# Four-layer graph network on eight cores: the last graph's end computed in two halves, and the tasks and loads in another order

## The diff under test

- The last graph's end is done in two halves of 128 nodes. The copy of the sums, the transposes, the division, the copy of the turned result, the projection, the moments, the root and the normalisation are each issued once for each half, into PSUM banks that the halves don't share. Each half has its own store.
- For that graph the addition of the residual on VectorE is gone: TensorE turns `x3T` back into the output bank with a transpose, and the projection accumulates onto it. VectorE reads moments and the final values from PSUM.
- The lists of all five engines are in another order: the loads (the first adjacency ahead of the first weights, the convolution's weights behind two parts of the others, `adj(3)` earlier), and the tasks of TensorE, VectorE, ScalarE and GpSimd throughout. The work of the tasks, and their number, are as before, the products with the idle tile included.

The diff, cut to the new functions, the loads, and the start and end of the lists; the lists between are moved about in the same manner.

```diff
+LAST = BATCH - 1
...
+        last_sums, last_turned, last_out = (score[1], la), (lc, turned), (node, score[0])
...
+            load_adj(0)
+            load_xT(0)
+            load_rows()
             load_consts(0, D, "w0_hom")
-            load_adj(0)
-            load_rows()
-            load_xT(0)
             load_consts(D, START["ident"], "w0_het")
             load_consts(START["ident"], LAYER_START, "front_const")
             load_adjT(0)
             load_xT(1)
             load_adj(1)
+            load_xT(2)
+            load_xT(3)
+            load_x(0)
             load_adj(2)
-            load_x(0)
-            load_xT(2)
+            load_x(1)
             load_adjT(1)
+            load_adj(3)
             load_consts(LAYER_START, SPLIT_START, "layer_const")
-            load_x(1)
-            load_conv2()
             load_adjT(2)
-            load_xT(3)
-            load_x(2)
             load_split(0)
             load_split(1)
+            load_conv2()
+            load_split(2)
+            load_x(2)
             load_x(3)
-            load_adj(3)
-            load_split(2)
             load_adjT(3)
-            for g in range(BATCH):
+            for g in range(LAST):
 
                 sp.wait_ge(ready["result"], T * (g + 1))
                 sp.dma_start(out[g], result[:, g].rearrange("p t d -> p (t d)")).then_inc(ready["stored"], 16)
-            sp.wait_ge(ready["stored"], 16 * BATCH)
+            for t in range(T):
+
+                sp.wait_ge(ready["result"], T * LAST + t + 1)
+                sp.dma_start(out[LAST][:, t * D:(t + 1) * D], result[:, LAST, t]).then_inc(ready["stored"], 16)
+            sp.wait_ge(ready["stored"], 16 * (LAST + T))
...
+            def last_layer_norm(t):
+
+                pool.wait_ge(moments_ready[3], T * LAST + t + 1)
+                pool.tensor_scalar(var_eps[3][:, t:t + 1], moments[3][:, t, 1:2], EPS, None, ALU.add).then_inc(var_eps_ready[3], 1)
+                pool.wait_ge(var_eps_ready[3], BATCH + t)
+                pool.tensor_tensor(rstd[3][:, t:t + 1], var_eps[3][:, t:t + 1], minus_half[:, 0:1], ALU.pow).then_inc(rstd_ready[3], 1)
...
+            def keep_last_sums(t):
+
+                act.wait_ge(ready["pv"], 2 * BATCH)
+                cols = slice(t * P, (t + 1) * P)
+                act.activation(oT[:, :, cols], att[:].rearrange("p (g n) -> p g n", g=2)[:, :, cols], ACT.Copy).then_inc(ready["oT"], 1)
+
+            def keep_last_oT(t):
+                act.wait_ge(ready["o_pT"], BATCH + t)
+                act.activation(oT_all[:, t * P:(t + 1) * P], last_turned[t][:, 0:P], ACT.Copy).then_inc(ready["oT_all"], 1)
...
+            front_het(1)
             front_exp(0)
             front_hom(1)
             degree(2)
-            front_het(1)
             front_gate(1)
-            front_het(2)
+            front_gate(2)
             keep_hT(0)
             front_exp(1)
             hidden(0)
+            front_hom(2)
+            degree(3)
+            split_weights(0)
+            front_het(2)
+            split_weights(1)
+            front_het(3)
+            front_hom(3)
+            keep_x2T(0)
             split_conv2(0)
             split_conv2(1)
-            front_hom(2)
+            messages(0)
             split_conv2(2)
-            split_weights(0)
+            keep_hT(1)
+            conv1_out(0)
             split_conv2(3)
-            split_weights(1)
-            keep_x2T(0)
-            keep_hT(1)
-            degree(3)
-            conv1_out(0)
-            front_gate(2)
-            split_weights(2)
-            front_gate(3)
+            hidden(1)
             squares(0)
             round_factors(0)
-            messages(0)
-            front_het(3)
-            hidden(1)
-            front_exp(2)
+            split_weights(2)
             nearness(0)
...
+            keep_turned(3, 3)
+            keep_oT(2)
+            keep_turned(3, 4)
+            keep_turned(3, 5)
             keep_values(3)
-            keep_turned(3, 3)
-            keep_turned(3, 4)
-            keep_oT(2)
-            keep_turned(3, 5)
             keep_turned(3, 6)
             keep_turned(3, 7)
-            keep_sums(3)
-            keep_oT(3)
+            keep_last_sums(0)
+            keep_last_sums(1)
+            keep_last_oT(0)
+            keep_last_oT(1)
...
+            def divide_last(t):
+
+                dve.wait_ge(ready["o_p"], BATCH + t)
+                by_head = last_sums[t][:, 0:N].rearrange("p (h c) -> p h c", c=ROWS)
+                inverse = inv_sum[:, t * HEADS:(t + 1) * HEADS].rearrange("p (h o) -> p h o", o=1)
+                dve.reciprocal(inverse, by_head[:, :, HD:HD + 1]).then_inc(ready["inv_sum"], 1)
+                dve.wait_ge(ready["inv_sum"], BATCH + t)
+                dve.tensor_tensor(o[:, t].rearrange("p (h d) -> p h d", d=HD), by_head[:, :, 0:HD], inverse.broadcast_to([P, HEADS, HD]),
+                                  ALU.mult).then_inc(ready["o"], 1)
+
+            def finish_last_moments(t):
+                dve.wait_ge(ready["wo_p"], BATCH + t)
+                wait(dve, "result", T * LAST)
+                dve.bn_stats(stats[3][:, t], last_out[t][:, N:N + D]).then_inc(stats_ready[3], 1)
+                dve.wait_ge(stats_ready[3], T * LAST + t + 1)
+                dve.bn_aggr(moments[3][:, t], stats[3][:, t]).then_inc(moments_ready[3], 1)
+
+            def finish_last_norm(t):
+                dve.wait_ge(rstd_ready[3], BATCH + t)
+                dve.tensor_scalar(result[:, LAST, t], last_out[t][:, N:N + D], moments[3][:, t, 0:1], rstd[3][:, t:t + 1],
+                                  ALU.subtract, ALU.mult).then_inc(ready["result"], 1)
...
-            divide(3)
+            divide_last(0)
+            divide_last(1)
             finish_norm(2)
-            finish_sum(3)
-            finish_norm(3)
+            finish_last_moments(0)
+            finish_last_moments(1)
+            finish_last_norm(0)
+            finish_last_norm(1)
...
+            def turn_last_sums(t):
+                pe.wait_ge(ready["oT"], BATCH + t)
+                for g in range(2):
+                    last = pe.transpose(last_sums[t][:, g * P:(g + 1) * P], oT[:, g, t * P:(t + 1) * P], const("ident"))
+                last.then_inc(ready["o_p"], 1)
+
+            def turn_last_o(t):
+                pe.wait_ge(ready["o"], BATCH + t)
+                pe.transpose(last_turned[t][:, 0:P], o[:, t], const("ident")).then_inc(ready["o_pT"], 1)
+
+            def residual_last(t):
+
+                if t == 0:
+                    pe.wait_ge(ready["v_one"], BATCH)
+                else:
+                    pe.wait_ge(ready["shifted"], T * (HEADS * LAST + 5))
+                pe.matmul(last_out[t][:, N:N + D], x3T[:, t * P:(t + 1) * P], const("ident"), is_transpose=True, start=True, stop=True,
+                          skip_group_check=True)
+
+            def project_last(t):
+                pe.wait_ge(ready["oT_all"], BATCH + t)
+                pe.matmul(last_out[t][:, N:N + D], oT_all[:, t * P:(t + 1) * P], const("wo"), start=False, stop=True, skip_group_check=True
+                          ).then_inc(ready["wo_p"], 1)
+
             warm(13)
             warm(1)
             warm(1)
             project_hom(0)
-            project_het(0)
             warm(1)
             warm(1)
+            project_het(0)
             front_aggregate(0)
+            project_het(1)
             project_hom(1)
-            project_het(1)
             warm(1)
             warm(1)
             warm(1)
@@ -1532,147 +1608,147 @@
             project_het(2)
             warm(1)
             front_aggregate(1)
-            warm(1)
             gin_aggregate(0)
+            project_hom(2)
             gin_hidden(0)
             warm(1)
             warm(1)
+            gin_out(0)
+            project_hom(3)
             warm(1)
-            project_hom(2)
-            gin_out(0)
+            warm(1)
+            project_het(3)
             front_aggregate(2)
-            project_het(3)
+            turn_x2(0)
+            prime_score()
             warm(1)
-            turn_x2(0)
-            project_hom(3)
+            message(0)
             gin_aggregate(1)
             embed(0)
-            message(0)
             gin_hidden(1)
...
             scores(3, 0)
             scores(3, 1)
+            values(3)
+            turn_weights(3, 0)
             turn_sums(2)
-            turn_weights(3, 0)
-            values(3)
             turn_weights(3, 1)
             turn_weights(3, 2)
             scores(3, 2)
             scores(3, 3)
             turn_weights(3, 3)
+            turn_o(2)
             turn_weights(3, 4)
-            turn_o(2)
             turn_weights(3, 5)
+            project(2)
             turn_weights(3, 6)
-            project(2)
             turn_weights(3, 7)
             weigh(3, 0)
             weigh(3, 1)
-            turn_sums(3)
-            turn_o(3)
-            project(3)
+            turn_last_sums(0)
```

(229 more changed lines are left out.)

56 lines of the change are left out of this document (26 added, 30 removed).

## The program it belongs to

```python
x = _layernorm(x + L0(x, adj))   # gated: sigmoid gate, adj @ (x @ theta) scaled by degree**-0.5, elu
x = _layernorm(x + L1(x, adj))   # (1 + eps) x + adj @ x, then two dense layers with relu
x = _layernorm(x + L2(x))        # two convolutions over the nodes (17 taps), exp(-distance) messages, a GRU cell
x = _layernorm(x + L3(x, adj, adj))

def L3(h, edge, adj_mask, W_q, W_k, W_v, W_e, W_o):   # 8 heads of 16 features
    q, k, v = heads(h @ W_q.T), heads(h @ W_k.T), heads(h @ W_v.T)
    scores = einsum('bhid,bhjd->bhij', q, k) / sqrt(16) + edge * W_e
    scores = where(adj_mask, scores, -inf)
    out = einsum('bhij,bhjd->bhid', softmax(scores), v)
    return out.transpose(0, 2, 1, 3).reshape(b, n, D) @ W_o.T
```

## The kernel as it stood

| | before |
|---|---|
| median of 3 runs | 149.44 us (148.92 to 150.2) |
| the profiled execution | 150.08 us, span of its slowest core 148.3 us |
| spans of the eight cores | 146.5 to 148.3 us |
| busy, TensorE matmuls | 134.2 us, 90% of the span |
| busy, VectorE / ScalarE / GpSimd | 103.0 / 98.3 / 68.2 us |
| transfers | 6.78 MB, most of it in the first 24 us |

### One profiled run, no edit

One profiled execution on the slowest core, in us unless ns is written; L12 is line 12 of the kernel. 1 busy time (PEld: TensorE's weight loads), 2 busy tenths in 40 slices (PEclk: granted clock), 3 DMA queues, 4 the chain that ended last, 5 costly groups with the idle time before them and its releaser, 6 DMA issues.

```text
span 148.3 us, 3270 instructions; the slowest of 8 cores (146.5 to 148.3 us)
## 1 busy us (share of the span) xinstructions
PE 134.2 (90%) x1100; PEld 113.7 (77%) x1100; DVE 103.0 (69%) x364; ACT 98.3 (66%) x227; POOL 68.2 (46%) x98
## 2 busy tenths in 40 slices
PE   6989787899989999999999999999999999899640
PEld 2376665899979898998996989999788878589330
DVE  6137755599588966989665577998579794678241
ACT  3347286693394579999997999986668745266210
POOL 2056772895507942222308502038930079993202
PEclk9999999999999999999999999999999999999955
DMA  3799994000000000000000000001000000000110
GB/s 102 162 269 316 309 326 152 5 0 0 4 0 2 0 4 0 0 2 0 4 0 0 7 0 0 0 7 35 0 0 4 0 0 4 0 0 3 39 35 35
DMA packets 4052, 6.78 MB, mean 46 GB/s; under 512 B 450, under 2 KB 2372, under 8 KB 3908
## 3 DMA queue, kind: packets, MB, share of 16 engines
q1 hardware_dynamic: 4036, 6.57, 14.7%
HBM read 6.05 MB, written 0.52 MB: 44 GB/s over the span
## 4 chain that ended last, share of the span: by engine, by line
PE 72%; ACT 8%; DVE 6%; issue 5%; DMA 3%; POOL 2%; SPq 1%; POOLq 1%; DVEq 0%; ACTq 0%
PE layer_bank_b L1330 15%; PE turn_bank L1470 8%; PE score_bank L1446 5%; PE att_bank L1497 5%; DMA consts<-in_packed 3%; PE node_bank L1277 3%; PE node_bank L1285 2%; PE layer_bank_a L1361 2%; ACT weights L615 2%; PE turn_bank L1476 2%; PE node_bank L1292 2%; PE att_bank L1515 2%; PE node_bank L1218 1%; PE turn_bank L1260 1%; PE node_bank L1400 1%
## 5 line engine op out<-in xcount | busy, mean ns | idle before, releaser
L312 POOL TENSOR_SCALAR var_eps<-moments 128x2 f32<-128x2 f32 x16 | 3.7, 230 | 52.0 <-DVE moments L870 51.9
L1031 DVE CUSTOM_DVE_ANT_0 weights<-score_bank,mask 128x256 f32<-128x256 f32 x44 | 16.1, 420 | 4.6 <-PE score_bank L1446 2.4
L1470 PE MATMUL turn_bank<-consts,weights 128*128 128x128 f32 x112 | 17.2, 276 | 0.9 <-DVE lowest L1031 0.4
L607 ACT ACTIVATE score_bank<-adj_in,minus_we 128x512 f32<-128x512 f32 x22 | 14.8, 684 | 2.3 <-DVE lowest L1031 1.3
L615 ACT ACTIVATE weights<-weights,lowest 128x256 f32<-128x256 f32 x32 | 13.9, 502 | 1.7 <-DVE lowest L1031 1.7
L1470 PEld LDWEIGHTS turn_bank<-consts,weights 128*128 128x128 f32 x112 | 12.6, 140 | 2.9 <-issue 2.1
L314 POOL TENSOR_TENSOR rstd<-var_eps,minus_half 128x2 f32<-128x2 f32 x16 | 11.5, 717 | 1.3
L359 POOL TENSOR_TENSOR edge<-edge,mask 128x512 f32<-128x512 f32 x10 | 11.7, 1168 | 0.8
L624 ACT ACTIVATE weightsT<-turn_bank 128x512 f32<-128x512 f32 x12 | 7.2, 597 | 6.6 <-PE turn_bank L1476 6.4
L1225 PE MATMUL layer_bank_c<-idle 128*128 128x512 bf16 x27 | 8.8, 460 | 1.3 <-POOL idle L317 1.3
L1330 PE MATMUL layer_bank_b<-c_hi,conv_lo 128*128 128x256 f32 x68 | 9.6, 287 | 0.0
(11 more groups left out here) (236 smaller groups left out, 413.0 us busy)
## 6 DMA issues: line engine op xcount, KB each, us to landing
weightsT<-in_conv SPq DMA_DIRECT2D x1, 1088.0 KB, 12.0
adj_in<-in_adj SPq DMA_DIRECT2D x4, 256.0 KB, 6.4
adjT_in<-in_adjT SPq DMA_DIRECT2D x4, 256.0 KB, 9.7
xT_in<-in_xT SPq DMA_DIRECT2D x4, 128.0 KB, 6.3
x_in<-in_x SPq DMA_DIRECT2D x4, 128.0 KB, 10.1
consts<-in_packed SPq DMA_DIRECT2D x1, 512.0 KB, 8.8
out<-result SPq DMA_DIRECT2D x4, 128.0 KB, 1.7
consts<-in_packed SPq DMA_DIRECT2D x1, 384.0 KB, 13.0
```

The lines of the kernel that those rows point to most:

```text
L607: act.activation(score_bank(a, h)[:], adj_in[:, a].rearrange("p t m -> p (t m)"), ACT.Copy, scale=minus_we[:, h:h + 1]).then_inc(ready["se ...
L1031: dve.tensor_tensor_reduce(out=weights[:, h % GH, cols], in0=score_bank(a, h)[:, cols], in1=bias[:, cols], scale=1.0, scalar=HUGE, op0=ALU ...
L1470: last = pe.matmul(turn_bank(a, h)[:, k * N + t * P:k * N + (t + 1) * P], weights[:, h % GH, t * N + k * P:t * N + (k + 1) * P], const("id ...
```

## A guess before measuring

TensorE was taken to bound the kernel in its middle, with the change acting at the end and in the start's gaps: 149.4 - 1.4 (end) - 0.6 (order) = 147.4 us, range 145.6 to 149.4.

## Timing with the edit

Run time went down by 1.7%.

| | before | after |
|---|---|---|
| median | 149.58 us | 146.85 us (146.65 to 147.01) |
| ratio | | 0.9831, 95% interval 0.9807 to 0.9854 |
| the profiled execution | 150.08 us, span 148.3 us | 146.82 us, span 144.9 us |
| spans of the eight cores | 146.5 to 148.3 us | 143.9 to 144.9 us |
| copy of the last attention sums starts | 137.66 to 138.90 us, median 138.0 | 136.41 to 137.47 us, median 137.0 |

The time fell by 2.7 us, 1.7%. Three runs of the kernel before, beside the last two experiments, in which one core took 149.5 to 150.4 us, are left out of all medians.

The account below looks back on a forecast made before the run.

Parts of the forecast that it names:

- the order of loads and tasks: At the start, weight copies on ScalarE move behind the needed one, the convolution's weights come later: 0.6 us net gain.
- the overlap of the halves: Last graph's end: the second half's copy, transpose and division run under the first half's; whole end 1.4 us sooner.
- The end's sum: From the copy at 138.90 us to the normalisation's end at 146.16 us: new chain ends near 144.8, 1.4 us sooner.
- turned result 0.4 us sooner: In the last graph's end, the first half's turned result is copied about 0.4 us sooner.
- addition gone for 0.42 us: In the last graph's end, the addition of 0.42 us goes.
- transposes back for 0.2 us: In the last graph's end, two added transposes of some 0.2 us, one of them hidden, stand against the gains.
- projection 0.6 us: Last graph's projection, 1.22 us for both halves at the low clock: first half's moments begin 0.6 us sooner.
- GpSimd's root for each half: Last graph's end: the 0.71 us root and a short addition come twice, the first partly hidden behind the second half's projection.
- the shorter last normalisation: At the very end, the last normalisation covers one tile, half of 0.60 us.
- The low clock: Last graph's projection counted at 1.22 us for both halves at the low clock, 0.59 over that stretch.
- gaps of TensorE between 20 and 40 us: TensorE busy 18.11 of 20 us; real gaps of 1.9 us, 1.3 of them before the second graph's aggregation.
- The prediction's rival: First graph's convolution or message sum stalls by 2 to 3 us, giving 150.5 us; slower by over 1%: 0.12.

Follow-up runs that it names:

- the last two experiments: Changed kernel with the old list of loads, 152.38 us; kernel before with the new end and the new list of loads, 154.29 us.

## Looking back

### Why the prediction was right, and which step of it missed

**The main cause is the end in halves: 1.5 of the 2.7 us.** With the new end alone, everything else as before, the kernel took 147.5 us beside 149.05 us (ratio 0.9886, interval 0.9854 to 0.9918). From the copy of the last attention sums to the end of the last normalisation it runs in 5.5 us on every core, where it took 6.75 us on six cores and 7.1 and 7.3 us on two. Behind that, the span ends some 0.15 us sooner, as the last store carries one half only (medians of 2.0 and 2.1 us). The prediction took 1.4 us from this chain, 0.6 us from the order of loads and tasks, and forecast 147.4 us; 146.85 us was measured. The direction, and the overlap of the halves as the main mechanism, were right. On the slowest core some 0.4 us of the 1.5 us is a low clock of TensorE that the new end avoids. Three steps of the prediction were not right, and that the total came so close is in part luck.

**The end's sum: two terms were too small, and they cancel.** On the slowest core of before, the prediction's terms (turned result 0.4 us sooner, addition gone for 0.42 us, transposes back for 0.2 us, projection 0.6 us) let the first half reach its statistics 1.2 us sooner. It reaches them 2.0 us sooner (2.73 instead of 4.74 us behind the start of the copy): the first half's projection begins 0.8 us sooner, and from there to the statistics it takes 0.5 instead of 1.7 us. Against that, GpSimd's root for each half was given no number; with 0.3 us counted for the shorter last normalisation, the 1.4 us leave 0.1 us for it. From the first statistics to the start of the last normalisation it takes 2.39 us, where it took 1.92 us: GpSimd costs 0.5 us. Its root took 0.58 us for one column beside 0.71 us for two, and a last normalisation of one half 0.41 us instead of 0.60 us for both.

**The addition is the small part.** Of the 0.42 us for the addition on VectorE, which a transpose on TensorE now replaces, the prediction gave 0.2 us back, so it counted 0.2 us. With the addition put back, once for each half, the end was 0.26 us longer (5.78 beside 5.52 us); the run times of the two kernels can't be told apart (146.88 and 146.85 us). So this term was about right. The overlap of the halves carries the rest.

**The low clock was kept for the new end, and it isn't there.** The prediction took the projection at 1.22 us and halved it. That is a duration at the low clock, which two cores of the profile before had (1.08 and 1.22 us) while six had 0.71 us. The rows of two of its cores (us, TensorE busy, granted clock, DMA share, GB/s): core 3, whose projection ran from 141.92 to 143.14 us, and core 2, where it ran from 140.70 to 141.41 us.

```profile
141.00:142.00 1.00, 0.52 (x3) 0.78 0.00 0
142.00:143.00 1.00, 1.00 (x4) 0.50 0.38 131
...
141.00:142.00 1.00, 0.42 (x4) 1.00 0.38 131
```

The granted clock fell from 2.4 to 1.2 GHz on every core of that execution; worked out from such rows, an estimate, at 141.0 us on the earliest core and at 143.1 us on the latest. Only where it came ahead of the projection's end did it cost anything. In the old end TensorE stood idle for 0.71, 0.81 and 0.47 us in turn ahead of the projection; in the new end it stands idle for 0.51, 0.35 and 0.1 us, the projections come sooner, and all ran at the full clock, 0.47 and 0.49 us for the two halves. The two cores that were hit have the lowest mean clocks, 0.977 and 0.979. Such a core (0.980 or less) was in 25 of the 27 runs of the kernel before beside the experiments, not always the same one and not always the slowest, and in none of the twelve runs of the changed kernel, of the new end alone and of the new end with the addition put back. Filling the old end's gaps with six idle products, nothing else changed, put the projection at 0.71 us on all cores and took the kernel from 149.7 to 149.2 us (ratio 0.9973, interval 0.9954 to 0.9992), the slowest core from 147.85 to 147.4 us and the median core by 0.1 us. So some 0.4 us of the end's gain on the slowest core is this. The Trainium skill, page "TensorE: Matmul & The Clock Gate", section "Part 1: The HAM clock gate", puts it as "the default state is throttled, and activity releases the throttle". The traces agree as far as they go: with the gaps filled all eight projections took 0.71 us, with the gaps six took that and two took 1.08 and 1.22 us.

**The order: the size was nearly right, the place was not.** With all loads and lists in the new order and the old end, the kernel took 148.66 us beside 149.05 us (ratio 0.9977, interval 0.9958 to 0.9996). The median core gained 0.75 us, the slowest 0.45 us, since with the old end the slowest was mostly a core whose projection ran at the low clock. On top of the new end the order is worth 0.7 us by the run times (147.5 and 146.85 us, not measured side by side). On one chip, the changed kernel with the addition put back took 0.6 us less than the new end alone, though its end is 0.25 us longer, which makes it 0.9 us, an estimate.

The prediction counted 0.6 us for gaps of TensorE between 20 and 40 us, above all one of 1.3 us before the second graph's aggregation. That gap is gone, and so is what made it long, a wait of ScalarE's list for a part of the weights (engine, waited for, us, times, longest, on the slowest core before):

```profile
ACT w_hi L470 <- DMA consts<-in_packed: 1.6, 1, 1.6
```

But others took its place: a wait of up to 1.0 us for the second graph's transposed adjacency and one of 0.4 us for the near edges. Over the first 40 us TensorE stood idle for 2.7 to 4.6 us on the 24 cores of the three kernels with the old loads and lists (before, the new end alone, the filled gaps), and for 3.0 to 4.3 us on the 24 cores of the three with the new ones (changed, the old end put back, the addition put back). That is no gain for a typical core. From 40 us to the copy of the last attention sums it was 2.35 to 2.52 us on all the former and 1.48 to 1.55 us on all the latter. So the order's gain is 0.9 us behind 40 us, which the prediction put at nothing. The slowest core before, then the slowest core after (us, TensorE busy, granted clock, DMA share, GB/s; from 80 to 120 us it is idle for 0.1 to 0.2 us in both):

```profile
0.00:40.00 40.00, 35.38 (x213) 1.00 0.51 152
40.00:80.00 40.00, 38.84 (x337) 1.00 0.00 1
120.00:138.90 18.90, 17.76 (x194) 1.00 0.03 9
...
0.00:40.00 40.00, 35.67 (x214) 1.00 0.53 153
40.00:80.00 40.00, 39.52 (x340) 1.00 0.00 1
120.00:137.47 17.47, 16.67 (x186) 1.00 0.03 10
```

The largest gap that closed lay ahead of the second graph's embedding, for VectorE's low part of the features (the slowest core before):

```profile
42.41 0.36 PE L1212 MATMUL layer_bank_b<-x2T_hi,w_hi 128*128 128x256 f32 x1 [0.64 <-DVE x2T_lo L927]
```

Against it stands a new one of 0.27 us for the near edges. Small ones closed between 60 and 80 us (0.3 us idle before, 0.03 to 0.05 us after) and behind 120 us (1.0 and 0.8 us). Which of the moved tasks closes which gap, no run separates.

**The way to a slower kernel was real, but in the pairing of lists and loads.** The prediction's rival was a stall of 2 to 3 us, by the later weights of the convolution or by the mask ahead of the near edges. The mask's came, at 0.7 us in all. The convolution's weights do land later (issued at 11.65 us and 12.7 us under way, where before it was 7.88 and 12.0 us), and in the changed kernel no engine waits for them, since ScalarE's list turns to them only behind the copy of the transposed features. With the old lists, the new loads and the new end the kernel took 154.3 us, with the new lists, the old loads and the new end 152.4 us. In both, ScalarE stood 3.7 to 5.2 us before a load that nothing near needed, everything behind it in its list stood, too, and TensorE was idle for 3.8 to 5.1 us. Behind that the granted clock was 0.57 over 8 us with the old loads, and 0.50 over the next 6 us with the new ones. The changed kernel moves both together and so avoids it.

### What to carry to other kernels

Where one item is left at the end and each engine only takes its turn, cut it in two and follow the halves through the engine that costs nearly the same per call, with a number for it in the sum. Here that is GpSimd, 0.23 and 0.58 us for each half; a third part would add about 0.8 us there, an estimate from these rows. Read the clock of the last stretch on every core before a duration from it goes into a sum: the slowest core of a profile may be the one that the low clock caught. Before a gain is put down to one gap that closed, add up the idle time of the engine that bounds the kernel, stretch by stretch and on all cores: the gap may only have moved. A list of loads and a list of tasks are one schedule; moving a task that waits for a load ahead of others, without its load, stops an in-order engine for all that stands behind it (3.8 to 5.1 us of idle TensorE here).

### What the runs showed of the hardware that was not expected

- The fall of the clock at the end comes at different moments on the cores of one execution, at the same gaps, so it hits single projections: 1.22 us where it began at 141.92 us (core 3), 1.08 us at 140.83 us (core 0), 0.71 us at 141.43 us (core 1) and 0.72 us at 141.23 us (core 6).
- An idle TensorE costs twice: behind a gap of 5.03 us eight products took 2.04 us, where eight of the same form took 1.05 us at the full clock.
- GpSimd's root takes 0.71 us for two columns and 0.58 us for one, so halving the work saves a fifth.
- VectorE's normalisation of 128x128 took 0.41 us from PSUM and 0.35 us from SBUF.
